# Reordering the instruction streams of a small normalise-and-convolve kernel, and moving one float32 image from ACT to DVE

## What was changed

Every engine gets a new order of calls. On PE `both_halves(4)` and `found()` come ahead of most matmuls of `keep_warm`; on DVE `accumulate(0)` and `accumulate(1)` are cut in two; on POOL `median_candidates` and `layer_affine` are each cut in two parts. Branch 3's scale and shift are made as branch 4's were (`late_rstd` on POOL, `late_fall` and `late_coefs` on DVE), and slot 1's `xn` is made by DVE in place of ACT. The diff, without the declarations of two semaphores and of a wider `fall`:

```diff
@@ -366,16 +368,19 @@
 
             pool.tensor_scalar(beta_up[:, 0:NB], par[:, 6:6 + NB], 1.0, None, ALU.add)
             link(pool.tensor_scalar(beta_up[:, POOL:POOL + 1], par[:, 6 + POOL:7 + POOL], -float(NB), None, ALU.add))
-            def layer_affine():
+            def layer_slope():
 
                 pool.wait_ge(half_ready, 1)
                 link(pool.tensor_tensor(lv[:, 1:2], lv[:, 0:1], par[:, 15:16], ALU.add))
                 link(pool.tensor_tensor(lv[:, 4:5], lv[:, 1:2], m_half[:, 0:1], ALU.pow))
                 link(pool.tensor_tensor(lv[:, 2:3], lv[:, 4:5], par[:, 12:13], ALU.mult))
+
+            def layer_shift():
+
                 link(pool.tensor_tensor(lv[:, 5:6], lv[:, 2:3], par[:, 14:15], ALU.mult))
                 pool.tensor_tensor(lv[:, 3:4], par[:, 13:14], lv[:, 5:6], ALU.subtract).then_inc(l1_ready, 1)
 
-            def last_coefs(b):
+            def late_rstd(b):
 
                 pool.wait_ge(agg_ready, turn(b) + 1)
                 pool.tensor_tensor(rstd[:, b:b + 1], bmv[:, b, 1:2], m_half[:, 0:1], ALU.pow).then_inc(last_rstd, 1)
...
@@ -395,33 +400,37 @@
                 pool.tensor_scalar(guess[:, 2:4], slope[:, 1:3], guess[:, 1:2], 1.0, ALU.add,
                                    ALU.mult).then_inc(edge_ready, 1)
 
-            def median_candidates():
+            def candidates():
 
                 pool.wait_ge(top_ready, 1)
                 pool.wait_ge(guess_ready, 3)
                 pool.tensor_scalar(far[:], top[:, 0:PICKS], low, FAR, ALU.is_lt, ALU.mult).then_inc(part_ready, 1)
+                pool.wait_ge(part_ready, 1)
+                pool.tensor_tensor(zc[:], far[:], top[:, 0:PICKS], ALU.add).then_inc(zc_ready, 1)
+
+            def candidate_weights():
+
                 pool.tensor_scalar(weight[:], top[:, 0:PICKS], low, FOUND / 2, ALU.is_lt,
                                    ALU.add).then_inc(part_ready, 1)
                 pool.tensor_scalar(sel[:, 2:3], top[:, PICKS:PICKS + 1], low, 1.0, ALU.is_ge,
                                    ALU.mult).then_inc(part_ready, 1)
-                pool.wait_ge(part_ready, 1)
-                pool.tensor_tensor(zc[:], far[:], top[:, 0:PICKS], ALU.add).then_inc(zc_ready, 1)
 
             def coefs(b):
 
+                done = pcoef_ready if b == POOL else coef_ready
                 pool.wait_ge(agg_ready, turn(b) + 1)
                 mean, var = bmv[:, b, 0:1], bmv[:, b, 1:2]
                 step(pool.tensor_tensor(rstd[:, b:b + 1], var, m_half[:, 0:1], ALU.pow))
                 step(pool.tensor_tensor(mean_g[:, b:b + 1], mean, par[:, b:b + 1], ALU.mult))
                 pool.wait_ge(pool_step, steps[0])
                 step(pool.tensor_tensor(shift[:, b:b + 1], mean_g[:, b:b + 1], rstd[:, b:b + 1], ALU.mult))
-                pool.tensor_tensor(ca[:, b:b + 1], par[:, b:b + 1], rstd[:, b:b + 1], ALU.mult).then_inc(coef_ready, 1)
+                pool.tensor_tensor(ca[:, b:b + 1], par[:, b:b + 1], rstd[:, b:b + 1], ALU.mult).then_inc(done, 1)
                 pool.wait_ge(pool_step, steps[0])
                 pool.tensor_tensor(cb[:, b:b + 1], beta_up[:, b:b + 1], shift[:, b:b + 1],
-                                   ALU.subtract).then_inc(coef_ready, 1)
+                                   ALU.subtract).then_inc(done, 1)
 
             def pool_branch():
-                pool.wait_ge(coef_ready, 2 * (turn(POOL) + 1))
+                pool.wait_ge(pcoef_ready, 2)
                 pool.tensor_scalar(pooled[:], praw[:], ca[:, POOL:POOL + 1], cb[:, POOL:POOL + 1],
                                    ALU.mult, ALU.add).then_inc(pooled_ready, 1)
 
...
@@ -457,22 +466,24 @@
                 pool.wait_ge(gated_ready, s + 1)
                 pool.tensor_tensor(outb[:, s], outb[:, s], gated[:, s], ALU.add).then_inc(out_ready[s], 1)
 
+            layer_slope()
+            median_slopes()
             coefs(0)
-            median_slopes()
+            median_edges()
             coefs(1)
-            median_edges()
             coefs(POOL)
+            candidates()
+            coefs(2)
+            late_rstd(3)
+            candidate_weights()
+            late_rstd(4)
             pool_branch()
-            coefs(2)
-            median_candidates()
-            coefs(3)
-            layer_affine()
-            last_coefs(4)
             round_weights()
             out_rstd(0)
+            out_base(0)
             out_rstd(1)
+            layer_shift()
             normalise(3)
-            out_base(0)
             out_base(1)
             out_add(0)
             out_add(1)
...
@@ -548,7 +559,7 @@
                 nc.scalar.activation(zoff[:], zrank[:], ACT.Abs, bias=mid[:, 0:1]).then_inc(zoff_ready, 1)
 
             def relu(b):
-                act.wait_ge(coef_ready, 2 * (turn(b) + 1))
+                act.wait_ge(late_ready, 2 * (b - 2)) if b >= 3 else act.wait_ge(coef_ready, 2 * (b + 1))
                 rb = r[:, b].rearrange("p s n -> p (s n)")
                 cv = conv[b % 3][:].rearrange("p c n -> p (c n)")
                 parts = (1, 1, 2) if b == NB - 1 else (4,)
...
@@ -596,12 +607,12 @@
             sign_pooled()
             magnitudes()
             sign_weights(2)
-            sign_weights(3)
             median_first()
             count(0)
+            sign_weights(3)
             sign_weights(4)
+            count(1)
             relu(0)
-            count(1)
             relu(1)
             count(2)
             relu(2)
...
@@ -611,10 +622,9 @@
             ternary_weights()
             lead(0)
             lead(1)
-            normalise(1)
             lead(2)
+            normalise(2)
             lead(3)
-            normalise(2)
             gate(0)
             gate(1)
             gate(2)
...
@@ -672,19 +682,19 @@
                     dve.wait_ge(other_ready, turn(b) + 1)
                     dve.bn_aggr(bmv[:, b], bst[:, b, 0:HALVES * n]).then_inc(agg_ready, 1)
 
-            def last_fall(b):
+            def late_fall(b):
 
                 dve.wait_ge(agg_ready, turn(b) + 1)
-                dve.scalar_tensor_tensor(out=fall[:], in0=bmv[:, b, 0:1], scalar=-1.0, in1=par[:, b:b + 1],
+                dve.scalar_tensor_tensor(out=fall[:, b:b + 1], in0=bmv[:, b, 0:1], scalar=-1.0, in1=par[:, b:b + 1],
                                          op0=ALU.mult, op1=ALU.mult).then_inc(fall_ready, 1)
 
-            def last_coefs(b):
-
-                dve.wait_ge(last_rstd, 1)
-                dve.wait_ge(fall_ready, 1)
-                dve.tensor_scalar(cb[:, b:b + 1], fall[:], rstd[:, b:b + 1], beta_up[:, b:b + 1], ALU.mult,
-                                  ALU.add).then_inc(coef_ready, 1)
-                dve.tensor_tensor(ca[:, b:b + 1], par[:, b:b + 1], rstd[:, b:b + 1], ALU.mult).then_inc(coef_ready, 1)
+            def late_coefs(b):
+
+                dve.wait_ge(last_rstd, b - 2)
+                dve.wait_ge(fall_ready, b - 2)
+                dve.tensor_scalar(cb[:, b:b + 1], fall[:, b:b + 1], rstd[:, b:b + 1], beta_up[:, b:b + 1], ALU.mult,
+                                  ALU.add).then_inc(late_ready, 1)
+                dve.tensor_tensor(ca[:, b:b + 1], par[:, b:b + 1], rstd[:, b:b + 1], ALU.mult).then_inc(late_ready, 1)
 
             def pooled_out():
 
...
@@ -704,10 +714,11 @@
 
             def accumulate(b, s0=0, s1=SLOTS):
 
-                dve.wait_ge(relu_ready, SLOTS * b + s1)
+                dve.wait_ge(relu_ready, SLOTS * b + (s1 if b == NB - 1 else SLOTS))
                 if b:
                     dve.wait_ge(acc_done, SLOTS * b)
                 else:
+                    dve.wait_ge(x_in[0], 16)
                     dve.wait_ge(xres_in, 16)
                 s = slice(s0, s1)
                 dve.scalar_tensor_tensor(out=acc[:, s], in0=r[:, b, s], scalar=2.0, in1=(acc if b else x_res)[:, s],
...
@@ -835,53 +846,58 @@
             pooled_out()
             pooled_stats()
             stats(1, 0)
+            stats(1, 1)
             gather(0)
             aggregate(0)
-            stats(1, 1)
-            stats(2, 0)
             gather(1)
+            median_second()
             aggregate(1)
-            median_second()
-            stats(2, 1)
             gather(POOL)
             aggregate(POOL)
+            stats(2, 0)
             median_bracket()
+            stats(2, 1)
+            median_under()
+            accumulate(0, 0, 2)
+            median_top()
+            accumulate(0, 2, 4)
             aggregate(2)
-            median_under()
-            median_top()
             stats(3, 0)
             stats(3, 1)
             median_mid()
-            accumulate(0)
+            stats(4, 0)
+            accumulate(1, 0, 2)
+            aggregate(3)
+            stats(4, 1)
+            late_fall(3)
             median_equals()
-            aggregate(3)
-            stats(4, 0)
-            stats(4, 1)
-            accumulate(1)
+            accumulate(1, 2, 4)
             aggregate(4)
-            last_fall(4)
+            late_coefs(3)
```

(57 more changed lines are left out.)

## The computation

```python
# x: (8, 64, 16, 16); _gn normalises groups of 2 channels over 16x16 pixels
x = x + L0(_gn(x))
x = x + L1(_gn(x))

def L0(x):          # five binarised convolutions and a pooled branch
    s = batchnorm(conv2d(binarize(mean(x, pixels)), binarize(w_pool)), g_pool, b_pool)
    s = s + clip(batchnorm(conv2d(binarize(x), binarize(w1)), g1, b1), -1, 1)
    for i, r in enumerate((1, 4, 8, 12)):
        y = conv2d(binarize(x), binarize(w3[i]), dilation=r, padding=r)
        s = s + clip(batchnorm(y, g3[i], b3[i]), -1, 1)
    return s        # batchnorm: mean and variance over images and pixels

def L1(x):
    s = 1 / max(median(abs(weight)), 1e-5)
    w_q = clip(round(weight * s), -1, 1) / s
    y = conv2d(x, w_q, padding=1)
    y = y * inv + (beta - running_mean * inv)   # inv = gamma / sqrt(running_var + eps)
    return y * sigmoid(y)
```

## The kernel as it stood

| what | value |
|---|---|
| runs | 46.61 us median of 3 (46.47 to 48.36) |
| the profiled execution: its own time | 45.23 us |
| its span | 43.4 us |
| PE busy | 32.6 us (75%) |
| DVE, ACT, POOL busy | 24.0 us (55%), 23.7 us (55%), 22.0 us (51%) |
| chain that ended last, by engine | PE 49%; POOL 13%; ACT 11%; DVE 9%; issue 8% |
| lines of it with the largest share | matmuls of `keep_warm` (L938) 18%; second layer (L1074) 10%; branches (L999) 9%; `relu` (L558) 7% |
| mean granted TensorE clock | 0.93 |

### One profiled run, no edit

How to read it: one execution, slowest core, us unless ns; L and a number is a source line. 1 busy time by engine, 2 the same in 40 slices (tenths; PEclk the granted TensorE clock), 3 DMA queues, 4 the chain that set the end, 5 groups by cost and what they waited for, 6 DMA issues and landing times.

```text
span 43.4 us, 1268 instructions
## 1 busy us (share of the span) xinstructions
PE 32.6 (75%) x481; PEld 25.3 (58%) x481; DVE 24.0 (55%) x69; ACT 23.7 (55%) x47; POOL 22.0 (51%) x72
## 2 busy tenths in 40 slices
PE   0999999899991999286999998804997999930000
PEld 0766876677580689164975795604665998910000
DVE  0006255392888239999940399979888606026000
ACT  3802259999329990460059934914109999892000
POOL 5888100400598988799998240085064790840000
PEclk9999999999999999998555999999999999999755
DMA  0286999994000000000000000000000000043070
GB/s 0 28 285 136 353 322 322 302 356 173 24 0 0 0 0 0 15 8 0 0 0 0 0 0 0 0 0 8 0 0 0 0 15 0 0 127 122 8 239 25
DMA packets 2168, 3.11 MB, mean 72 GB/s; under 512 B 368, under 2 KB 1136, under 8 KB 2160
## 3 DMA queue, kind: packets, MB, share of 16 engines
q1 hardware_dynamic: 2160, 3.01, 21.9%
HBM read 2.48 MB, written 0.52 MB: 69 GB/s over the span
## 4 chain that ended last, share of the span: by engine, by line
PE 49%; POOL 13%; ACT 11%; DVE 9%; issue 8%; ACTq 1%; POOLq 0%; DVEq 0%
PE conv L938 18%; PE conv L1074 10%; PE conv L999 9%; ACT r L558 7%; PE tally L1032 4%; POOL weight L403 3%; POOL rstd L414 3%; DVE acc L713 2%; ACT gated L578 2%; POOL yrstd L440 2%; PE tally L944 1%; ACT hi L565 1%; PE small L981 1%; DVE bmv L670 1%; DVE outb L820 1%
## 5 line engine op out<-in xcount | busy, mean ns | idle before, releaser
L938 PE MATMUL conv<-ones 128*128 128x256 bf16 x78 | 13.6, 333 | 2.8 <-DVE yst L790 1.5
L938 PEld LDWEIGHTS conv<-ones 128*128 128x128 bf16 x78 | 8.7, 121 | 5.5 <-DVE yst L790 1.8
L558 ACT ACTIVATE r<-conv,cb,ca 128x1024 f32<-128x1024 f32 (+2 forms) x7 | 6.5, 957 | 4.5 <-POOL cb L420 3.2
L999 PE MATMUL conv<-xsgn,wsgn 64*64 64x128 bf16 (+7 forms) x148 | 7.4, 294 | 0.9 <-ACT r L558 0.9
L656 DVE BATCH_NORM_STATS2 bst<-conv 128x6 f32<-128x512 f32 x10 | 6.6, 677 | 1.1 <-PE conv L999 1.1
L713 DVE SCALAR_TENSOR_TENSOR acc<-r,acc 128x1024 f32<-128x1024 f32 (+2 forms) x6 | 5.6, 935 | 0.3 <-ACT r L558 0.3
L999 PEld LDWEIGHTS conv<-xsgn,wsgn 64*64 64x64 bf16 x148 | 4.7, 106 | 1.7 <-issue 1.0
L414 POOL TENSOR_TENSOR rstd<-bmv,m_half 128x1 f32<-128x1 f32 x5 | 2.9, 589 | 2.9 <-DVE bmv L673 2.7
L1074 PE MATMUL conv<-hi,wt 64*64 64x225 f16 (+2 forms) x72 | 3.9, 266 | 0.2 <-ACT hi L565 0.2
L500 ACT ACTIVATE wsgn<-wraw 128x576 bf16<-128x576 f32 (+1 forms) x5 | 2.9, 600 | 2.1 <-DMA wraw<-wsign_d 2.1
L1074 PE MATMUL conv<-lo,wt 64*64 64x225 f16 (+2 forms) x72 | 3.9, 266 | 0.0
(11 more groups left out here) (133 smaller groups left out, 58.1 us busy)
## 6 DMA issues: line engine op xcount, KB each, us to landing
wraw<-wsign_d SPq DMA_DIRECT2D x4, 288.0 KB, 4.2
x<-x_d SPq DMA_DIRECT2D x3, 256.0 KB, 3.7
out_d<-outb SPq DMA_DIRECT2D x4, 128.0 KB, 3.4
wt_raw<-wtern_d SPq DMA_DIRECT2D x1, 288.0 KB, 5.3
wflat<-wflat_d SPq DMA_DIRECT2D x1, 144.0 KB, 3.5
wraw<-wsign_d SPq DMA_DIRECT2D x1, 64.0 KB, 2.4
par<-par_d SPq DMA_DIRECT2D x1, 8.0 KB, 3.7
```

The lines of the kernel that those rows point to most:

```text
L558: nc.scalar.activation(rb[:, n], cv[:, n], ACT.Relu, bias=cb[:, b:b + 1], scale=ca[:, b:b + 1]).then_inc(relu_ready, k)
L938: nc.tensor.matmul(where[:, 0:2 * P], ones[:].bitcast(BF16)[:, 0:P], ones[:].bitcast(BF16), start=True, stop=True)
L999: last = nc.tensor.matmul(o[target(part, CROSSED[c]), :, y0:y1, x0:x1], wsgn[part, BOFF[b] + t], xsgn[part, c * PER:(c + 1) * PER, y0 + dy ...
```

## Forecast, written ahead of the run

The prediction took a chain into branch 4's coefficients, with PE late to both_halves(4), as the bound. Its terms: 2.5 - 0.5 - 0.3 = 1.7 us gained, giving 44.9 us, 8 times in 10 between 44.0 and 46.7.

## Timing with the edit

The kernel now needs 8.8% less time.

The kernel after took 41.03 us (median of 10 runs, 40.48 to 45.45), the kernel before 45.77 us (10 runs, 44.40 to 48.36): a ratio of 0.912, interval 0.905 to 0.919. The ratios with an interval compare only those runs of each kernel that lie within 1.5% of its fastest, so they can differ from the ratio of the medians (here 0.896). The profiled execution took 40.37 us, its span is 38.6 us.

What follows compares the result with a forecast made beforehand.

Steps and rivals of the forecast that it cites:

- branch 4's aggregation waited on PE's list: DVE idles 2.28 us before branch 4's aggregation because PE first waits for POOL's candidates, spreads them and runs eight dummies.
- the aggregation near 22.0 us: On DVE, branch 4's aggregation comes after stats(4, 1), the spreading and half of accumulate(1), 2.5 us earlier than 24.53.
- the loss at the second layer: At the second layer's start, lo(0) is late by about 1.4 us; PE's matmuls cover about 0.9, 0.5 us shows.
- the two normalisations on DVE: normalise(0) and normalise(1), with out_means(1) and layer_scale, stand ahead of rest(0) and make lo(0) about 1.4 us late.
- 0.3 us off for the first branches and the split accumulations: A loss of 0.3 us taken off the gain for the split accumulations and the longer queue at the first branches.
- The tail: The end of the kernel stays as it is, with no gain or loss.
- The way to be slower: PE idles about 2 us before found(), the clock stays at 0.56 through the second layer: 2 to 3 us, about 47.6.

## Looking back

### Why the prediction was wrong

The direction was right (44.9 us and faster were forecast), the size was not: 41.03 us lies below the range of 44.0 to 46.7 us, and the gain of 4.74 us is almost three times the 1.7 us of the forecast sum. The forecast also started from 46.61 us, the median of three runs; that of ten is 45.77 us.

**The main cause, as measured.** The stretch from branch 0's to branch 4's aggregation (the two steps in which DVE merges a branch's statistics) fell from 13.57 to 9.60 us in the profiles, 3.97 us of the span's 4.8 us. In that stretch DVE's rows show 4.04 us of waiting before and 0.51 us after: the new order gives DVE work where it waited, and takes matmuls that nobody reads (dummies) from in front of those it waits for. It took the lists of four engines together. The table splits the stretch at the end of branch 4's statistics; each line is one profile.

| kernel | median, us | up to the end of branch 4's statistics, us | from there to branch 4's aggregation, us |
|---|---|---|---|
| before | 45.77 | 10.17 | 3.40 |
| after | 41.03 | 8.66 | 0.94 |
| after, PE's order undone: dummies ahead of the spreading and of branch 4's halves | 45.05 | 8.64 | 4.44 |
| after, POOL's order undone: the weights ahead of zc | 44.43 | 8.65 | 2.23 |
| after, ACT's order undone: relu(0) ahead of count(1), and PE's sum of that count inside branch 3 | 46.20 | 10.68 | 1.51 |
| after, DVE's order undone: accumulate(0) and (1) out of its idle time | 43.09 | 9.87 | 1.24 |
| before, with the new order of its middle on PE, POOL and DVE | 43.98 | 10.21 | 1.64 |

So the orders of PE and POOL set the second part, those of ACT and DVE the first. The parts overlap, and the last column holds half-clock time in every line but that of the kernel after: the spreading alone took 1.12 to 1.65 us there and 0.94 us at the full clock. With PE's order alone undone the kernel took 45.05 us, ratio 1.024 to the kernel before (1.009 to 1.039), so none of the gain was left, though a part of that loss is clock. With the same order and eight more dummies, in a run where the clock came back at 21 us, everything behind was 3.2 us late, of which an estimated 1.7 us is order. PE's order isn't enough either: the new order of its spreading and halves alone, in the kernel before, gave 45.23 us (its two fastest runs 1.021 of the kernel before's, 1.014 to 1.028). There 14 dummies stood ahead of found() for 2.95 us, at the half clock of that run.

**Right: branch 4's aggregation waited on PE's list.** The prediction named the 2.28 us that DVE idled ahead of it, and the dummies and POOL's weights behind that wait. (DVE did not idle straight from 21.13 us, the end of the statistics: it ran accumulate(1) first.) Of that wait 0.15 us is left, and the size was right too: the forecast put the aggregation 0.87 us behind the statistics, and it came 0.94 us behind them. That part fell by 2.46 us, of which some is clock (below), which the forecast did not price.

**The step that failed: the aggregation near 22.0 us.** It came at 20.16 us. This term of the sum was forecast as 2.5 us and measured 4.37 us, because the forecast left the end of branch 4's statistics where it was, at 21.13 us (the only time that it gives for it), and they ended at 19.22 us. The prediction had no term for these 1.91 us. 0.40 us of them lie ahead of branch 0's aggregation, where the same eight dummies took 1.87 us in one trace and 1.03 us in the other; the other 1.51 us are the fall from 10.17 to 8.66 us in the table. With count(1) ahead of relu(0) on ACT, DVE has the median's bracket at 12.93 in place of 15.45 us, and it spends its idle time on accumulate(0):

```profile
15.45 0.22 DVE L729 SCALAR_TENSOR_TENSOR bracket<-tally,slope,guess 128x2 f32<-128x2 f32 x1 [1.03 <-PE tally L944]
```

This line is of the kernel before. With ACT's order undone alone the statistics ended 2.0 us later than in the kernel after, with DVE's undone alone 1.2 us later. What followed moved with the aggregation: relu(4) started at 22.21 us, where 24.2 us was forecast.

**Missed: what the half clock cost the kernel before.** The prediction quoted the granted clock of 0.56 between 20 and 23 us and priced it only as a danger to the kernel after. In the profile before, the spreading took 1.62 and eight dummies 1.71 us; at the full clock they took 0.94 and 1.03 us, so about 1.4 us of the old path was half-clock time. Over runs, the kernel before took 43.49 to 43.89 us with a clock of 0.99 or more but 45.77 us in the median, the kernel after 40.83 and 41.03 us. About 2.9 us of the gain stands at the full clock and is order; the other 1.9 us or so goes with the clock. The page "TensorE: Matmul & The Clock Gate" of the Trainium skill, section "The HAM clock gate", says that the throttled level is the default and that activity releases it; the traces agree on the two levels (0.50 and 1.00, that is 1.2 and 2.4 GHz). The order and the clock hang together: 6 of 12 recorded runs of the kernel after had a clock of 0.98 or more, and 3 of 22 before; with any of the four orders undone, none of 16. That the order keeps the clock up is not shown by a run that changed the clock alone.

**Half right: the loss at the second layer.** 0.5 us was forecast, and from the layer's first matmul to the last sums the kernel after took 6.06 us against 5.50 us, a loss of 0.56 us. But the two normalisations on DVE that the prediction blamed are not the reason: with slot 1's image back on ACT, PE idled 0.36 us at the same place (0.37 us with the move) and the kernel took 40.59 us. DVE waited for POOL's affine terms, which stand behind the second output root (0.68 us with the move, 1.00 us without). No run moved them.

**Wrong by little: 0.3 us off for the first branches and the split accumulations.** No loss showed. The first branches' new order gave time, and the step from branch 4's aggregation to the output statistics took 4.45 us against 4.86 us. The tail, forecast as unchanged, gave 0.4 us: from the last sums to the end the span has 4.1 us against 4.5 us, with 2.7 against 3.4 us for an output transfer in the median. No run explains that, and none undid branch 3's late coefficients or the order at the end by themselves.

**The way to be slower** was a clock that falls and stays low through the second layer. The kernel after can have a low clock: one of its 12 recorded runs took 45.45 us at a mean of 0.80, but it has no profile, so where the clock was low is not known. It was no worse than the kernel before's own such runs (46.55 us at 0.78). In the profile PE idled 0.54 us before found(), not the 2 us of the forecast, and the clock stayed at 1.00 through the layer. A low clock through most of the layer is on record with PE's order undone: 0.50 from 27 to 39 us, in the run of 47.91 us.

### What to carry to other kernels

- A matmul put in only to keep the clock up costs nothing while it ends before PE's next real work could start (in the kernel after, 14 took 1.70 us and PE still waited 0.54 us behind them). When others wait behind it, it costs its full length, nearly doubled at the half clock (eight took 1.03 or 1.89 us). Put each such group behind the matmuls that others read, and ask what PE's next reader is: moving the group once moved the wait to the next reader, found(), with 2.95 us of dummies ahead of it.
- When engines run fixed lists, take the stretch between two milestones as the measure and undo one engine's list at a time; look also far upstream for what lets an idle engine start on work it has to do anyway. Here two calls exchanged on ACT, with one sum moved on PE, shifted by 2.0 us an event some 7 us behind them.
- Record the clock with each run. Here two medians differ by 4.74 us and the same kernels at the full clock by 2.9 us. Ask of every undone order whether its run also lost the clock.

### What the runs showed of the hardware that was not expected

- The clock can fall after short idle times. PE idled 1.45 us before 19.91 us in the kernel with ACT's order undone, and the clock fell after 20 us (0.82 from 20 to 21 us, then 0.50); it idled 1.22 us before 18.18 us with DVE's order undone, and it fell after 19 us. But an idle time of 0.68 us before 17.3 us was followed by a fall at 18 us in one kernel and by none in the kernel after. What decides it stays open.
- The granted clock of a profile does not tell the whole. From 1 to 6 us it reads 1.00 in the kernels before and after, but the first 16 dummies took 3.59 and 3.19 us and the next eight 1.87 and 1.03 us, while later at 1.00 fourteen took 1.70 us.
- A tiny POOL operation took several times as long beside a large DVE operation with two inputs from SBUF. The 128x3 weight operation started 0.01 us ahead of accumulate(0) in the kernel before and took 1.42 us; in the kernel before with PE's move it ran ahead of accumulate(0) in 0.34 us, and the 128x1 sel operation behind it, beside accumulate(0), took 1.36 us (0.31 us in the kernel before, where it ran after accumulate(0)). "GPSIMD Engine Reference" of the Trainium skill, in its section "Specifications", says that POOL shares its SBUF interfaces with VectorE and is in contention with DVE instructions with two SBUF inputs; the traces agree.

```profile
18.27 0.34 POOL L403 TENSOR_SCALAR weight<-top,bracket 128x3 f32<-128x3 f32 x1
18.58 1.36 POOL L405 TENSOR_SCALAR sel<-top,bracket 128x1 f32<-128x1 f32 x1
```

These two lines are from the timeline of the kernel before with PE's move; accumulate(0) ran there from 18.61 to 19.84 us.
